# A graph layer with residual and norm: the steady loop unrolled, edges one step behind nodes, the bias product over 128 partitions

## The diff under test

All loops over groups are unrolled in all engines, so that waits are on constants. Step t computes the nodes of group t and the edges of group t-1; there are 50 steps. The gathered rows and the edge rows have rings of eight (four before), and POOL scatters six groups behind the gather. The index lists are loaded once with 128 edges in a row, transposed by PE and kept as tables for all groups; small index loads for each group, the comparison of neighbouring destinations and the scatter index on DVE for each group are gone. An edge now sits in partition p of block j as edge 128 j + p, so that two strided accesses become plain. Padded destinations are held to N-1 in the table, and the gather of destinations has no bounds check. The bias product has 128 rows, 125 of them zero. The halved last store and the special sharing of the last normalisations are gone, and the first loads come in another order.

```diff
-PEEL = 5
+AHEAD = 8
+LATE = 6
...
-        b_parts = sb("b_parts", [3, W], BF16)
-        ones = sb("ones", [3, P], BF16)
+        b_parts = sb("b_parts", [P, W], BF16)
+        ones = sb("ones", [P, P], BF16)
...
-        src_x = sb("src_x", [P, RING, QUAD, P])
-        dst_x = sb("dst_x", [P, RING, QUAD, P])
-        edge_z = sb("edge_z", [P, RING, QUAD, P])
+        src_x = sb("src_x", [P, AHEAD, QUAD, P])
+        dst_x = sb("dst_x", [P, AHEAD, QUAD, P])
+        edge_z = sb("edge_z", [P, AHEAD, QUAD, P])
...
+            for what, array in ((SRC, src_pad[0:E_PAD]), (DST, dst_pad[1:1 + E_PAD]), (NEXT, dst_pad[2:2 + E_PAD])):
+                rows = array.rearrange("(c p) -> c p", p=P)
+                sp.dma_start(list_rows[:, 0, what, :], rows[0:P, :]).then_inc(lists_in, 16)
+                sp.dma_start(list_rows[0:REST, 1, what, :], rows[P:COLS, :]).then_inc(lists_in, 16)
...
-            with sp.Fori(0, LOOPS) as i:
-                for r in range(PEEL, PEEL + RING):
-                    load_x(i, r)
-                    load_edges(i, r)
-                    store(i, r - RING)
...
+            for t in range(STEPS + 2):
+                if has_nodes(t + 3):
+                    load_x(t + 3)
+                if 2 <= t + 2 < GROUPS:
+                    load_same(t + 2)
+                if has_nodes(t - 2):
+                    store(t - 2)
...
-                pe.matmul(out_ps[:, bank, :], ones[:, :], b_parts[:, :], start=True, stop=False, skip_group_check=True)
+                pe.matmul(out_ps[:, place % 2, :], ones[:, :], b_parts[:, :], start=True, stop=False, skip_group_check=True)
...
+            def turn_lists():
+
+                pe.wait_ge(lists_f, 2)
+                for what, to in ((SRC, edge_ps[:, 0, 0:COLS]), (DST, edge_ps[:, 0, COLS:2 * COLS]), (NEXT, edge_ps[:, 1, 0:COLS])):
+                    pe.transpose(to[:, 0:P], list_rows_f[:, 0, what, :], ident[:, :])
+                    pe.transpose(to[:, P:COLS], list_rows_f[0:REST, 1, what, :], ident[0:REST, 0:REST]).then_inc(lists_turned, 1)
...
-                act.activation(edge_h[:, :].rearrange("f (p j) -> f j p", j=QUAD),
-                               edge_ps[:, 0, :].rearrange("f (j p) -> f j p", j=QUAD), ACT.Relu,
-                               bias=b_h[:, :]).then_inc(h_done, 1)
...
+                act.activation(edge_h[:, :], edge_ps[:, 0, :], ACT.Relu, bias=b_h[:, :]).then_inc(h_done, 1)
...
+            edge_relu(GROUPS)
+            normalise(GROUPS - 1, ACT_RUNS[2])
+            normalise(GROUPS - 1, ACT_RUNS[3], last=True)
+            deviation(GROUPS)
...
+                dve.tensor_tensor(edge_pre[:, :], edge_ps[:, 0, :], summed[:, t % 2, :], ALU.add).then_inc(edge_pre_done, 1)
...
+            dve.memset(b_parts[:, :], 0.0).then_inc(parts_cleared, 1)
...
-                                            bass.IndirectOffsetOnAxis(ap=dst_i[:, q, j:j + 1], axis=0),
-                                            bounds_check=N - 1, oob_is_err=False).then_inc(dst_gathered[q], 16)
...
+                                            bass.IndirectOffsetOnAxis(ap=dst_i[:, c + j:c + j + 1], axis=0)).then_inc(dst_gathered[q], 16)
...
+            def scatter_group(g):
+
+                q = g % AHEAD
+                index = out_t[:, QUAD * g:QUAD * (g + 1)]
+                if g == 0:
+                    pool.wait_ge(tables_made, 4)
+                    pool.wait_ge(any_far_made, 1)
+                pool.wait_ge(dve_normed, g + 2)
+                after = min(g + 1, GROUPS - 1)
+                pool.wait_ge(z_stored[after % RING], stored(after))
+                if g >= CHECKED:
+                    pool.wait_ge(z_stored[(GROUPS - 1) % RING], stored(GROUPS - 1))
+                    scatter(edge_z[:, q], index, scattered[q])
+                    return
...
+            for g in range(GROUPS):
+                gather(g)
+                if g >= LATE:
+                    scatter_group(g - LATE)
+            for g in range(GROUPS - LATE, GROUPS):
+                scatter_group(g)
```

More of the change, by code:

```diff
@@ L68, in gnn_resnorm, with has_nodes, has_edges, there @@
     kept_index = nc.dram_tensor("kept_index", [GROUPS * P, QUAD], I32).ap()
+    def has_nodes(t):
+        return 0 <= t < GROUPS
+    def has_edges(t):
+        return 1 <= t <= GROUPS
+    def there(t, what):
+        return has_edges(t) if what in ("src", "dst", "edge") else has_nodes(t)
+    turn_place, out_place = {}, {}
+    for t in range(STEPS):
+        for what in (0, 1, 2, "src", "dst", 3):
+            if there(t, what):
+                turn_place[t, what] = len(turn_place)
+    for t in range(STEPS + 1):
+        for s, what in ((t - 1, 3), (t - 1, "edge"), (t, 0), (t, 1), (t, 2)):
+            if there(s, what):
+                out_place[s, what] = len(out_place)
     with ExitStack() as ctx:
@@ L75, in sem, with sems @@
             return ctx.enter_context(nc.semaphore(name))
-        def sems(name):
-            return [sem(f"{name}{q}") for q in range(RING)]
+        def sems(name, n):
+            return [sem(f"{name}{q}") for q in range(n)]
         turned_ps = ctx.enter_context(nc.psum_tensor("turned_ps", [P, 2, W], F32))
@@ L250, in load_same, with load_x @@
[L250 to L253, removed]
-                sp.dma_start(same[:, q, :], row).then_inc(same_in[q], 16)
[L256 to L260, removed]
+            def load_x(t):
+                q = t % RING
+                if t >= RING:
+                    sp.wait_ge(z_done, out_place[t - RING, 3] + 1)
+                rows = x[first_node(t):first_node(t) + NODES, :].rearrange("(p j) f -> p j f", j=ROWS)
+                sp.dma_start(node_x[:, q], rows).then_inc(x_in[q], 16)
@@ L262, in store, with load_same @@
+            def load_same(g):
+                q = g % RING
+                wait(sp, sum_done, g - RING + 1)
+                row = goes_on[EDGES * g:EDGES * (g + 1)].rearrange("(a w) -> a w", a=1).partition_broadcast(P)
+                sp.dma_start(same[:, q, :], row).then_inc(same_in[q], 16)
+            def store(t):
+                q = t % RING
+                sp.wait_ge(act_normed, t + 1)
+                sp.wait_ge(dve_normed, t + 1)
+                if t == 0:
                     full = (NODES - SHORT) // ROWS
@@ L272, in lists, with load_bias @@
                 return name.rearrange("(a b) -> a b", a=SPLIT)
+            def load_bias(tile, array, loaded):
+                with nc.allow_non_contiguous_dma(reason="one bias in a partition"):
+                    sp.dma_start(tile[:, :], array.rearrange("(p a) -> p a", a=1)).then_inc(loaded, 16)
             for tile, first in ((this_dst, 0), (next_dst, 1)):
@@ L277, in _ @@
             sp.dma_start(lists(src_pad[0:E]), lists(src)).then_inc(edges_ready, 16)
-            halves = "(k p) f -> p k f"
-            sp.dma_start(w_upd1[:, :, :], upd_w1.rearrange(halves, p=P)).then_inc(upd1_in, 16)
+            with nc.allow_non_contiguous_dma(reason="one edge in a partition"):
+                for tile, array in ((src_first, src), (dst_first, dst)):
+                    sp.dma_start(tile[:, :], array[0:EDGES].rearrange("(j p) -> p j", p=P)).then_inc(first_in, 16)
             sp.wait_ge(pads_made, 3)
@@ L288, in _ @@
             sp.wait_ge(in_order, 1)
[L289 to L296, removed]
-            sp.dma_start(w_out[:, :], upd_w2).then_inc(w_out_in, 16)
+            for what, array in ((SRC, src_pad[0:E_PAD]), (DST, dst_pad[1:1 + E_PAD]), (NEXT, dst_pad[2:2 + E_PAD])):
+                rows = array.rearrange("(c p) -> c p", p=P)
+                sp.dma_start(list_rows[:, 0, what, :], rows[0:P, :]).then_inc(lists_in, 16)
+                sp.dma_start(list_rows[0:REST, 1, what, :], rows[P:COLS, :]).then_inc(lists_in, 16)
+            sp.dma_start(w_out[:, :], upd_w2).then_inc(w_out_in, 16)
+            sp.wait_ge(split_made, 3)
+            sp.wait_ge(parts_cleared, 1)
+            for k in range(3):
+                sp.dma_start(b_parts[k:k + 1, :], b_split[:, k, :, :].rearrange("a q f -> a (q f)")).then_inc(parts_in, 16)
+            sp.dma_start(all_before[:, :], whole(dst_pad[0:E_PAD])).then_inc(before_in, 16)
             sp.dma_start(w_msg2[:, :], msg_w2).then_inc(fold_in, 16)
@@ L301, in _ @@
             load_bias(b_h, msg_b1, message_weights_in)
[L302 to L306, removed]
-            load_x(0, 1)
+            load_x(1)
             sp.wait_ge(all_same_made, 1)
@@ L327, in _ @@
[L327 to L338 removed]
+            load_same(0)
@@ L339, in _ @@
+            load_same(1)
+            load_x(2)
+            for t in range(STEPS + 2):
[5 more added lines that the diff above has]
+                    store(t - 2)
             for q in range(RING):
-                sp.wait_ge(z_stored[q], stores_of(q))
+                sp.wait_ge(z_stored[q], stored(max(g for g in range(GROUPS) if g % RING == q)))
@@ L351, in turn @@
                 elif what == "dst":
-                    pe.wait_ge(dst_gathered[q], 16 * QUAD * use(i, r))
```

(223 more changed lines are left out.)

498 lines of the change are left out of this document (184 added, 314 removed).

## What the kernel has to compute

```python
# x: 100000 x 128 fp32; src, dst: 25000 edge ends, sorted by dst
edge_input = concatenate([x[src], x[dst]], axis=-1)
h = relu(edge_input @ msg_w1 + msg_b1)
message = h @ msg_w2 + msg_b2
messages = segment_sum(message, dst, num_segments=100000)
u = relu(concatenate([x, messages], axis=-1) @ upd_w1 + upd_b1)
out = layernorm(x + u @ upd_w2 + upd_b2)          # over the 128 features, eps 1e-5
```

## Where the time went without the edit

| what | value |
|---|---|
| time, median of 3 runs | 808.49 us (808.38 to 808.59) |
| the profiled execution: time / span | 808.8 us / 807.3 us |
| PE busy, 40 to 760 us | all of it in each window; 15.53 us in 760 to 807 |
| DVE busy, 200 to 300 us | 92.79 us |
| ACT busy, 200 to 300 us | 89.10 us |
| POOL busy, 200 to 300 us | 76.50 us in 78 instructions |
| granted PE clock, every window from 0 to 760 us | 1.00 |
| DMA share, 200 to 300 us | 0.58 (196 GB/s) |
| two starts of the same POOL gather, one group apart | 657.71 and 673.19 us: 15.48 us |
| L528 ACT relu with strided output, 128x512 | 1177 ns |
| L499 ACT relu, 128x512 | 680 ns |
| L675 DVE add with strided operands, 128x512 | 1077 ns of one (200 to 600 us) |
| first PE transpose of nodes | starts at 13.15 us |
| last scatter | starts at 797.32 us |

### Its profile

One profiled execution on the slowest core, in us unless ns is written; L12 is line 12 of the kernel. 1 busy time (PEld: TensorE's weight loads), 2 busy tenths in 40 slices (PEclk: granted clock), 3 DMA queues, 4 the chain that ended last, 5 costly groups with the idle time before them and its releaser, 6 DMA issues. The chain is left out here.

```text
span 807.3 us, 18075 instructions
## 1 busy us (share of the span) xinstructions
PE 762.1 (94%) x4515; PEld 571.2 (71%) x4515; DVE 710.5 (88%) x1607; ACT 678.2 (84%) x1417; POOL 581.4 (72%) x599
## 2 busy tenths in 40 slices
PE   3999999999999999999999999999999999999940
PEld 2777777777777777777777777777777777777720
DVE  3889989999998998998999899999899999989970
ACT  2688988989898898898898989889889898998960
POOL 4775777777777777777777777777777777777334
PEclk9999999999999999999999999999999999999985
DMA  5656456556546645645654664664565565464140
GB/s 178 182 145 211 161 192 226 174 166 228 195 160 211 218 160 200 224 165 179 229 183 157 225 208 157 206 226 157 194 225 171 168 230 192 160 210 158 75 174 27
DMA packets 56235, 147.47 MB, mean 183 GB/s; under 512 B 26764, under 2 KB 34070, under 8 KB 43803
## 3 DMA queue, kind: packets, MB, share of 16 engines
q1 hardware_dynamic: 37401, 110.30, 38.9%
q0 software_dynamic: 18816, 36.97, 15.7%
HBM read 84.71 MB, written 64.30 MB: 185 GB/s over the span
## 5 line engine op out<-in xcount | busy, mean ns | idle before, releaser
L518 ACT ACTIVATE node_z<-node_z,shift,scale 128x128 f32<-128x128 f32 x723 | 297.1, 483 | 0.8 <-DVE shift L635 0.8
L820 POOL DMA_INDIRECT out<-edge_z,out_i x196 | 194.7, 993 | 81.4 <-issue 74.4
L809 POOL DMA_INDIRECT src_x<-in_x,src_i x196 | 188.3, 961 | 74.7 <-issue 58.9
L814 POOL DMA_INDIRECT dst_x<-in_x,dst_i x196 | 197.2, 1006 | 59.8 <-issue 58.5
L404 PE MATMUL out_ps<-w_out,node_u 128*128 128x128 f32 x1568 | 227.0, 288 | 0.0
L404 PEld LDWEIGHTS out_ps<-w_out,node_u 128*128 128x128 f32 x1568 | 189.7, 191 | 44.5 <-issue 44.2
L602 DVE TENSOR_TENSOR node_xT<-turned_ps,node_xT 128x512 fp32r<-128x512 f32 x196 | 134.3, 685 | 53.8 <-ACT node_xT L492 50.4
L622 DVE BATCH_NORM_STATS2 stats<-node_z 128x6 f32<-128x256 f32 x392 | 150.2, 425 | 0.1
L499 ACT ACTIVATE node_u<-pre_ps,b_u 128x512 f32<-128x512 f32 x196 | 133.2, 680 | 9.7 <-PE pre_ps L369 2.7
L617 DVE TENSOR_TENSOR node_z<-out_ps,node_x 128x512 f32<-128x512 f32 x196 | 133.7, 682 | 6.9 <-PE out_ps L404 2.1
L360 PE MATMUL turned_ps<-ident,node_x 128*128 128x128 f32 x784 | 118.6, 274 | 7.0 <-DMA node_x<-in_x 7.0
(11 more groups left out here) (83 smaller groups left out, 1016.4 us busy)
## 6 DMA issues: line engine op xcount, KB each, us to landing
node_x<-in_x SPq DMA_DIRECT2D x49, 1024.0 KB, 7.3
out<-node_z SPq DMA_DIRECT2D x47, 1024.0 KB, 4.9
same<-goes_on SPq DMA_DIRECT2D x49, 128.0 KB
src_x<-in_x,src_i POOLq DMA_INDIRECT x196
dst_x<-in_x,dst_i POOLq DMA_INDIRECT x196
out<-edge_z,out_i POOLq DMA_INDIRECT x196, 2.2
out<-node_z SPq DMA_DIRECT2D x2, 512.0 KB
out<-node_z SPq DMA_DIRECT2D x1, 832.0 KB
```

The lines of the kernel that those rows point to most:

```text
L518: scaled = act.activation(z, z, ACT.Identity, bias=shift[:, r % 2, b:b + 1], scale=scale[:, r % 2, b:b + 1])
L809: pool.indirect_dma_start(src_x[:, q, j, :], None, x[:, :], bass.IndirectOffsetOnAxis(ap=src_i[:, q, j:j + 1], axis=0)).then_inc(src_gathe ...
L814: pool.indirect_dma_start(dst_x[:, q, j, :], None, x[:, :], bass.IndirectOffsetOnAxis(ap=dst_i[:, q, j:j + 1], axis=0), bounds_check=N - 1 ...
L820: pool.indirect_dma_start(out[:, :], bass.IndirectOffsetOnAxis(ap=index[:, j:j + 1], axis=0), rows[:, j, :], None, bounds_check=N - 1, oob ...
```

## Forecast, written ahead of the run

TensorE sets the pace before, GpSimd would limit after, with a floor of 766 us. From 808.5 us, 31 off for the bias, 12 added for the extra step, 4 and 5 off: about 780 us, range 764 to 804.

## Measured

The kernel now needs 4.1% less time.

The changed kernel takes 775.71 us (median of 4 runs, 773.89 to 777.13) against 808.54 us before; the ratio is 0.9593, 95% interval 0.9576 to 0.9611, so it is 4.1% faster. The profiled execution took 773.89 us, its span 772.2 us.

A forecast was written before the change was run, and what follows sets the result against it.

The forecast's parts named there:

- TensorE's pauses at the bias: TensorE, around each of 5 bias products a step: about 0.09 us on either side, up to 0.9 us a step, 0.65 counted.
- The doubt that the pause belongs to the change from fp32 to bf16: TensorE's bias product: the pitch change may in part belong to the change of type, so 0.65 us a step was counted.
- GpSimd as the floor: GpSimd's gathers and scatters would limit next: 750 us, 7 at the start, 9 of landing and end, 766 us.
- a sum of 780: Whole kernel: 808.5 - 31 + 12 - 4 - 5, about 780 us.
- The first issue: Start of the kernel: a start some 3 us earlier, giving GpSimd room.
- the 750: GpSimd's issues: 15.3 us a step with 4 x 0.04 us saved by gathers without the bound, 750 us in all.
- the 31 us of the sum: TensorE over 48 steps: the gain counted at the bias products gives 31 us.
- one more step, of edges only: End of the kernel: the added step adds about 12 us of latency.
- eight scatters instead of twelve after the last store: End of the kernel: eight ready scatters after the last store instead of twelve give back 5 us.
- The 4 us for a shorter first step: Start of the kernel: step 0 without edges gives back 4 us.
- The bound: GpSimd's gathers of destinations: without the bounds check, 4 gathers a step save 4 x 0.04 us.
- The rival of 812 us: TensorE: the bias pause stays with the type change, 15.48 us a step; the extra step makes about 812; slower had 0.09.

## Looking back

### Why the prediction was right, and which terms were not

**Main cause.** The kernel became 33 us faster because GpSimd now issues its 588 indirect DMAs without a break: from 7.67 to 760.97 us, 753.3 us, where before it took 789.1 us, with 29.9 us of waits (8.9 us near the start, for a free place in the ring of four and for index loads, and 22.5 us for the rows and stores of the last groups, less five usual distances of 0.3 us) and 5.8 us more in the issues. The waits for the last groups went because TensorE's step fell from 15.48 to 14.11 us: with the bias product over 3 rows again and all else changed, the kernel took 811.0 us, and GpSimd waited 39.5 us for the last groups. But this alone gives nothing, and it takes several parts of the change together. With the 128-row bias alone in the kernel before, it took 810.9 us, and with the gather of destinations without a bound besides, 806.3 us. With the bound put back and all else changed, it took 795.7 us.

**TensorE's pauses at the bias: right, and under-sized.** The prediction said that the bias product over 128 rows takes away pauses of 0.09 us on either side of the 3-row product, up to 0.9 us a step, and counted 0.65. The step fell from 15.48 to 14.11 us, by 1.37. Putting the 3 rows back into the changed kernel gave 15.40 us, so the bias is worth 1.3 us, 0.26 for each of 5. A third pause lay in the w_out product behind the bias: its eight pieces took 1.00 us from start to the next product with 3 rows and 0.89 with 128. The doubt that the pause belongs to the change from fp32 to bf16 is refuted, as the same types in the same order follow each other without it. The Trainium skill, "TensorE: Matmul & The Clock Gate", section "Step-by-step: what each phase is for", says that weight loads are pulled ahead of running matmuls where the row groups don't conflict or the load goes to the background buffer. In these traces the 128-row load starts 0.11 us ahead of its matmul, the 3-row one starts with it. Which of the two conditions the 3-row load misses, no run here shows.

**GpSimd as the floor: the floor was right, the path was not.** The prediction gave 7 + 750 + 9 = 766 us for GpSimd's issues as a floor under a sum of 780, in which TensorE and its last step set the end. In fact GpSimd set the end. The measured terms are 7.7 + 753.3 + 11.2 = 772.2 us of span. The first issue came 1.6 us earlier than before, where 3 were taken, and in the 750 two errors nearly cancel: a gather without the bound is 0.06 us cheaper and not 0.04, which takes off 4 us, and issues held by VectorE's scans add 7.8 us. TensorE met GpSimd at 514 us, after 34 steps; it had saved over 45 us by then, more than the 31 us of the sum, and the surplus turned into waits for gathered rows (17.9 us, eight times).

**The end: terms that did not reach the time.** The prediction charged 12 us for one more step, of edges only, at the end and gave back 5 for eight scatters instead of twelve after the last store. The extra step is there (PE's last product starts at 737.53 us), but it lies beside scatters that GpSimd still had to issue until 761 us, so neither term reached the time. The 4 us for a shorter first step had no place either: they lay on TensorE. With the measured 1.37 us a step the sum would have been 808.5 - 66 + 12 - 4 - 5, about 746 us, below the floor, and the floor of 766 would have been the forecast. That 780 lands 4 us from 775.7 is in part luck: a gain taken at half its size was met by terms that did not count.

**The bound: mis-sized.** Leaving the bounds check out of the gather of destinations was taken at 0.04 us for each gather, 8 us in all. Put back into the changed kernel it cost 20.0 us. Its own price is 0.06 us for each, 11.8 us. Another 6.4 us came from issues that begin within a VectorE scan and are held by it: they cost 14.2 us more than others of their kind with the bound, and 7.8 us without it. With one of the scan's two inputs read from PSUM, the message bias left out of the sums and the bound kept, the kernel took 779.9 us instead of 795.7, and no issue was held.

**The rival of 812 us** said that the pause belongs to the change of type and stays, and that the extra step makes the kernel slower. That is what 3 rows do in the changed kernel: 811.0 us. With 128 rows the pause went.

**What the prediction did not see** is that a faster TensorE is worth nothing in the old loop. With the 128-row bias alone GpSimd's long waits fell from 31.4 to 16.5 us, but its issues took 16.4 us more, as one in nearly every step began within a VectorE scan. In that loop VectorE writes the edge rows one step after they are gathered, into a ring of four, and waits for a scatter that GpSimd issues in that same step: it waited in 37 steps, 37.0 us. That this wait is what brings scan and scatter together was not shown by a run of its own. In the changed kernel the edges come one step later. Depth is the smaller part: with rings of four and the scatter five groups behind in the changed kernel it took 780.4 us. The lag, the unrolled loops and the lighter VectorE (busy for 13.8 us of a step of 14.11 in the changed kernel; with the strided add and the index work still in the old loop, the first steps took 14.95 us, with VectorE busy for 95% of the time) were not run apart, so how the rest divides among them stays open.

### What to carry to other kernels

When two engines have nearly the same step (here 15.48 and 15.45 us), a gain on one of them may show only if the other is eased too; look for what ties the two, a wait or an operation that holds the other's, and price both before adding the gains up. A small product with few rows inside a stream of full ones can cost more than its own time, as here, where its weight load and the next one did not start ahead: pad it with zero rows and compare the distances of starts. Where GpSimd issues DMAs without a pause, look for VectorE operations during which an issue takes longer than usual (here the scan with two inputs in SBUF), and try one input from PSUM where the result allows it.

### What the hardware showed that was not expected

- With the bounds check in the changed kernel, a GpSimd DMA issue that began within the first 1 us of a 1.26 us VectorE scan with both inputs in SBUF ended 1.99 to 2.11 us after the scan's start (21 of 22), so it took up to 2.06 us instead of 1.00. With one input in PSUM, none of 44 issues begun within a scan was over 1.2 us. This agrees with the Trainium skill, "SBUF — State Buffer", section "Who interferes with whom", which has a VectorE instruction with two SBUF inputs contend with a GpSimd instruction that reads SBUF, the one that starts first blocking the other. The other direction does not show in the length of a scan: scans that started 0.16 to 0.24 us behind an issue took their usual 1.27 us.
- The two engines can go in step, in or out of each other's way. In the kernel before, from about 90 us on, the gather issues began 0.16 to 0.24 us before the scan and again 1.05 to 1.14 us into it, step after step, both at about the usual 1.00 us. With the 128-row bias alone in the kernel before, scatter issues began 0.63 to 0.96 us into the scan and took 1.10 to 1.44 us in nearly every step from 300 us on.
- A bounds check on the indirect gather of destinations costs 0.06 us of issue (1.00 against 0.94 us), or 5% of GpSimd's 1.3 us for each.
